# Running the row maxima of a causal attention six steps ahead of the scores instead of three

**Profile.** One profiled execution on the slowest core, in us unless ns is written; L12 is line 12 of the kernel. 1 busy time (PEld: TensorE's weight loads), 2 busy tenths in 40 slices (PEclk: granted clock), 3 DMA queues, 4 the chain that ended last, 5 costly groups with the idle time before them and its releaser, 6 DMA issues. The chain is left out here.

```text
span 1082.2 us, 15346 instructions
## 1 busy us (share of the span) xinstructions
PE 953.4 (88%) x5728; PEld 602.5 (56%) x5728; DVE 671.2 (62%) x1053; ACT 441.8 (41%) x626; POOL 195.8 (18%) x238
## 2 busy tenths in 40 slices
PE   3936799999999999999989985777999999999996
PEld 2523444444444444444444431676888888888886
DVE  7626666666765666656766631646765765666675
ACT  1110156556564556545655565231223223222221
POOL 7400011221111111121112211348500000000000
PEclk9875588888986898878888988868999999999998
DMA  5390003332122211322122002414200000000000
GB/s 161 117 204 30 17 13 74 76 67 52 31 51 52 61 35 38 62 52 46 28 61 52 24 21 78 119 45 125 65 2 19 0 0 19 0 0 19 0 0 19
DMA packets 42884, 52.26 MB, mean 48 GB/s; under 512 B 11024, under 2 KB 30480, under 8 KB 41744
## 3 DMA queue, kind: packets, MB, share of 16 engines
q1 hardware_dynamic: 42832, 51.55, 19.8%
HBM read 33.97 MB, written 17.56 MB: 48 GB/s over the span
## 5 line engine op out<-in xcount | busy, mean ns | idle before, releaser
L573 ACT ACTIVATE probs<-psum 128x1024 f32<-128x1024 f32 (+3 forms) x384 | 301.5, 813 | 265.5 <-PE psum L630 265.2
L674 DVE TENSOR_REDUCE max_parts<-psum 128x8 f32<-128x1024 f32 (+2 forms) x192 | 235.4, 1226 | 191.1 <-PE psum L605 191.0
L630 PE MATMUL psum<-qs,ks 64*128 64x512 f32 (+3 forms) x768 | 175.1, 454 | 34.6 <-DMA qs<-max_rows 32.5
L644 PE MATMUL psum<-probs,v_aug 128*32 128x512 f32 (+3 forms) x1536 | 189.2, 571 | 0.2 <-POOL probs L550 0.2
L630 PEld LDWEIGHTS psum<-qs,ks 64*128 64x128 f32 x768 | 85.9, 220 | 181.7 <-ACT probs L573 104.8
L550 POOL TENSOR_SCALAR_AFFINE_SELECT probs<-probs 128x512 f32<-128x512 f32 x128 | 81.2, 634 | 450.5 <-ACT probs L573 450.5
L957 ACT ACTIVATE mid<-psum 128x512 f32<-128x512 f32 x80 | 47.8, 597 | 244.2 <-PE psum L980 244.2
L681 DVE TENSOR_REDUCE max_parts<-psum 128x1 f32<-128x512 f32 x192 | 130.5, 680 | 0.0
L1068 DVE TENSOR_TENSOR mid<-mid,psum 128x512 f32<-128x512 f32 x80 | 54.9, 687 | 104.8 <-ACT mid L957 104.3
L605 PE MATMUL psum<-ku,qs 64*128 64x128 f32 (+2 forms) x704 | 114.9, 400 | 5.3 <-DVE max_parts L674 5.3
L599 PE MATMUL psum<-causal_r,ident_r 128*128 128x128 f32 (+2 forms) x256 | 76.6, 385 | 28.1 <-DVE ks L699 20.6
(11 more groups left out here) (125 smaller groups left out, 1011.1 us busy)
## 6 DMA issues: line engine op xcount, KB each, us to landing
qs<-q_parts SPq DMA_DIRECT2D x64, 128.0 KB, 4.5
y_sums<-y_sb SPq DMA_DIRECT2D x32, 256.0 KB, 2.0
wl_raw<-in_L_ffn_we_dram SPq DMA_DIRECT2D x36, 128.0 KB, 2.2
ku<-k_parts SPq DMA_DIRECT2D x32, 128.0 KB, 5.0
ks<-k_parts SPq DMA_DIRECT2D x32, 128.0 KB, 5.1
x_sb<-in_L_attn_x_dram SPq DMA_DIRECT2D x4, 512.0 KB, 7.3
q_parts<-w_hi SPq DMA_DIRECT2D x8, 256.0 KB
k_parts<-k_parts_sb SPq DMA_DIRECT2D x16, 128.0 KB
```

Of the source, the lines that this page charges most:

```text
L573: act.activation(probs[:, s % (LAG + 1), 2 * hh:2 * hh + 2, off:TT], psum[:, 2 * hh:2 * hh + 2, off:TT], ACT.Exp, scale=SCALE).then_inc(p_ ...
L630: last = pe.matmul(bank[2 * hh + hp][:, off:TT], ks[buf][rows, c * P:(c + 1) * P], qs[buf][rows, hh, half * TT + off:(half + 1) * TT], sta ...
L644: last = pe.matmul(bank[sum_bank][32 * h:32 * h + 32, off:TT], v_aug[:, group, c, :], probs[:, s % (LAG + 1), h, off:TT], start=(c == 0), ...
L674: dve.tensor_reduce(out=max_parts[:, :, h0:h1, slice(*tiles), slot], in_=psum[:, wide_bank:wide_bank + 2, :].rearrange("p a (s w) -> p (a ...
```

**Starting point.**

| what | value |
|---|---|
| time, median of 3 runs | 1063.87 us (1062.9 to 1075.25) |
| profiled execution | 1083.95 us, span of its instructions 1082.2 us |
| mean granted clock of TensorE | 0.862 |
| TensorE matmuls busy | 953.4 us (88%) |
| VectorE busy | 671.2 us (62%) |
| ScalarE busy | 441.8 us (41%) |
| GpSimd busy | 195.8 us (18%) |

**Reference program.**

```
q = (x @ wq) ...; k = (x @ wk) ...; v = (x @ wv) ...      # 32 heads of q, 8 of k and v
att = jnp.einsum('bhqd,bhkd->bhqk', q, k) / math.sqrt(HD)
att = jnp.where(mask[None, None, :, :], -jnp.inf, att)    # causal
att = jax.nn.softmax(att, axis=-1)
y = jnp.einsum('bhqk,bhkd->bhqd', att, v)
```

**Change tried.**

`AHEAD` goes from 3 to 6: eighteen pairs of maxima are issued before the first scores instead of fifteen, and in each step the pair issued is three further on, so that the last maxima of the next group go out in step 5 instead of step 8. GpSimd's split of the next group's maxima stands behind step `NSTEP - AHEAD + 1`, which is now 7, instead of behind step `NSTEP - AHEAD`, which was 9. Nothing else changes, and no instruction is added or removed.

```
-AHEAD = 3
+AHEAD = 6
...
-                        if s == NSTEP - AHEAD and group + 1 < GROUPS:
+                        if s == NSTEP - AHEAD + 1 and group + 1 < GROUPS:
                             split_rows(group + 1)
```

**Estimate beforehand.** The prediction took TensorE to be bound by 32.5 us of stalls on row maxima and the low clock behind them. Saving 85.2, less 7.0 lead-in and 3 handover, is 75.2; 1063.87 - 75.2 + 8.5 = 997 us, range 978 to 1041.

**After the run.** The kernel now needs 5.8% less time.

The changed kernel takes 1006.99 us, median of four runs (1006.09 to 1008.32), against 1069.56 us for the kernel before beside it. The ratio is 0.9416 with a 95% interval of 0.9338 to 0.9494: 5.8% faster. The forecast was 997 us and 0.88 for this sign. The profiled execution took 1008.32 us with a span of 1006.6; the working had given 1009 for it.

A forecast was written before the change was run, and what follows sets the result against it.

The forecast's parts named there:

- The stall goes whole: At group boundaries, TensorE's wait for row maxima, 2.11 us in group 4, vanishes, with 7.4 us of slack.
- The clock stays up: At group boundaries the granted clock no longer falls once the stall is gone; a group takes 28.75 us instead of 34.11.
- The reason that I gave from group 15: In group 15 TensorE is busy only 14.67 of 17 us, yet the clock is 1.00, so thin steps keep it up.
- group 0: Group 0 still begins at the low clock and keeps its 38.69 us less its stall of 2.75: 35.94.
- The lead-in: Before the first scores, 18 pairs of maxima run instead of 15, costing +7.0 us.
- Group 14: The last group issuing no next maxima lacks six pairs instead of three: 28.75 - 5.4 = 23.35 us.
- the handover term: In the loop, pairs meet other steps and TensorE may wait on VectorE: +3 us, bounds 7 gain to 14 more.
- From the profile to the median: Whole kernel: profile 20.1 us above the median, 8.5 of it assumed not there to gain: 1063.87 - 75.2 + 8.5 = 997.
- The second (VectorE as the pace): In the groups, the clock stays up but handovers to VectorE stretch a group to 31 us: 1028 us, chance 0.06.
- the fourth (the rows still late): At group boundaries, something in SyncE's order holds the rows; old time plus the lead-in, 1068 us, chance 0.05.
- the third, late stacks: In step 6, stack loads come too late, stalling TensorE x us in 14 groups: -28 + 14x, chance 0.03.
- The first: At group boundaries, the stall goes but the clock falls anyway because steps 10, 11, 0 are thin: 1039 us, chance 0.12.

The follow-up runs named there:

- edit 2: GpSimd's split of the next group's maxima moved behind step 7's turn, ahead of the mask of step 8; with AHEAD 6, as in the changed kernel, 1006.99 us.
- the first experiment: The kernel before with AHEAD left at 3 and only GpSimd's split moved, ahead of the mask of step 9: 999.89 us, ratio 0.9451.
- edit 1: AHEAD raised from 3 to 6 against the kernel before; with the split left behind the mask of step 9, 1146.12 us, ratio 1.0713.
- AHEAD 4: The changed kernel with AHEAD 4 instead of 6, the split still behind step 7's turn: 997.35 us, ratio 0.9407.
- the two kernels with the lead-in filled: Matmuls of constants added in the lead-in: to AHEAD 4 with the split early, 987.58 us; to the changed kernel (AHEAD 6), 992.89 us.
- the run with the shorter stall: The changed kernel with one more SyncE wait holding back the reads of the row maxima until step 11's first scores: 1034.54 us, ratio 0.9606.
- the second experiment: The changed kernel (AHEAD 6) with the split put back behind the mask of step 9: 1146.12 us, ratio 1.0713 to the kernel before.
- the two kernels with the stall filled: Six matmuls of constants ahead of the wait for the maxima: in the kernel before, 1030.02 us; in AHEAD 6 with the split late, 1046.05 us.

**Why the prediction was right, and where it was off.**

**The stall goes whole.** Right. The slack came out at 9.4 - 2.7 = 6.7 us, 7.4 predicted; the rows land as soon after step 5 as worked out, but the group's end is also sooner. The stack loads, now due in step 6, made TensorE wait nowhere. But I put the gain down to both edits and saw only half of their relation: the 2.34 us that POOL's order cost in group 4 was more than the stall itself, 2.11, so edit 2 in a form for AHEAD 3 would have done, as the first experiment shows, and edit 1 without edit 2 loses 7%.

**The clock stays up.** Right, and shown by filling the stall: of the 85.1 us that groups 1 to 14 gained, 52.7 are the clock, 27.7 the stalls, and 4.7 come with the order of AHEAD 6. The working had 82.4 for these fourteen groups: 29.8 (32.5 less the 2.75 ahead of group 1) for the stalls, 2.7 for the three pairs fewer in group 14, and what is left, 49.9, for the clock. The reason that I gave from group 15 was weaker than I took it for. In the changed kernel the clock fell there for a few microseconds, 0.93 in the window shown, with no stall in it; TensorE was busy for 20.71 of 24.1 us, where the groups before it have 98.6%. Thin steps aren't harmless in themselves. The clock fell in group 15 of AHEAD 4 too, behind a stall of only 0.16 us, and not at all there in the two kernels with the lead-in filled. The sign that I gave, a clock of 1.00 from the middle of group 0 to group 15, held at neither end.

The Trainium skill, "TensorE: Matmul & The Clock Gate", section "Why this matters for your kernels", ties the fall to long idle gaps. The prediction calls the gap that it names longer than any stall here; that isn't so of the last one, 3.76 us ahead of group 15. The other 14 are 1.62 to 2.95 us, shorter than that gap, and the clock fell with each of them; in the run with the shorter stall one of 1.20 us sufficed once and one of 1.27 did not. So the runs disagree with it as a limit, and agree that idleness can bring the fall. The Trainium skill, same page, section "HAM oscillation — how this bites in real kernels", prices time at the lower level at half of itself; group 4 before, 34.11 less 2.11 of stall against 28.54 in the first experiment, lost 3.5 us in some 10, and group 12 of the shorter stall lost 40.1 - 29.3 = 10.8 us in 27 (40.0 x 0.34 / 0.5). The half is an upper end here.

**The terms of the sum.** A full group: 28.75 predicted, 28.44 measured. The lead-in: +6.98 predicted; the first scores came 7.97 later, of which 0.97 was there before it began (the first group's transpose starts at 119.51 instead of 118.54), so 7.0. Group 14: 23.35 predicted, 24.82 measured. The term that was mis-sized is group 0: 35.94 predicted, 40.13 measured (172.79 - 132.66). I had carried over its old time less the stall; but with AHEAD 6 the low clock lasts longer into the group, 29.9 us instead of 19.7. Its first five steps, all at the low clock in both, are hardly longer: 18.9 us against 18.3. The low stretches of the kernel before and of the changed kernel, from the first scores on:

```profile
124.70:144.30 19.60, 18.61 (x82) 9.50 (x81) 10.94 (x13) 8.57 (x12) 4.35 (x5) 0.50 0.04 11
```

```profile
132.70:162.50 29.80, 29.08 (x129) 14.52 (x127) 15.44 (x19) 13.66 (x17) 4.82 (x7) 0.50 0.04 12
```

The three other traces with AHEAD 6 and a bare lead-in have 29.7 to 31.0 us there, those with AHEAD 3 or 4 have 10.2 to 20.7. So it goes with AHEAD 6; why the clock comes back later there isn't shown. For groups 1 to 13, 28.44 against 28.75 is 4 us less than worked out, where the handover term had put +3. TensorE's weight loads do wait more on VectorE than before, but no full group took longer than worked out for it. These errors cancel: 433.0 + 3 predicted for the fifteen groups, 434.6 measured.

**From the profile to the median.** This step failed. I took 20.1 us off the profile and gave back 8.5; the changed kernel's median, 1007, is the time of its profile, and the forecast of 997 was 10 us low. So the whole of the 20.1 us, and not 8.5, was something that the changed kernel doesn't have. The kernel before scatters, from 1055 to 1088 us over all batches, with the longer runs at the lower mean clock (1055.49 at 0.894, 1087.82 at 0.860). That the clock stays down longer behind the stalls in some runs than in others fits this, and inside the one trace groups 1 to 13 do differ, from 32.6 to 38.4 us; but no second trace of the kernel before shows it. The changed kernel, with no fall in groups 1 to 14, spreads over 2.2 us. Stalls aren't the only source of scatter, though: the split alone spreads over 12.4 us (995.93 at a mean clock of 0.937 to 1008.28 at 0.917), and AHEAD 6 with the lead-in filled over 13.1 (987.93 at 0.956 to 1000.98 at 0.942), though both run groups 1 to 14 at 1.00 in their profiled executions, the fastest of their runs. Had I taken the whole 20.1 us as this spread, the forecast would have been 1009.

**The rivals.** The second (VectorE as the pace) and the fourth (the rows still late) show in no group; the third, late stacks, neither. The first is excluded for groups 1 to 14 by the window at 1.00. The price of the fourth was wrong: rows still late with AHEAD 6 is the second experiment, and that isn't the old time plus the lead-in, 1068 us and within 2%, but a ratio of 1.0713. I had taken it that late rows would cost no more than before, and the longer stretches at the low clock came on top. Its chance of 0.05 belonged to the slower side.

**What to carry to other kernels.**

A short, regular stall of TensorE can cost more in the clock behind it than in itself: read the granted clock of the stretch after the stall, and price a step from rows at either level. Before moving work further ahead, look along the dependent path for an instruction that waits in another engine's queue behind something it doesn't need; here one place in GpSimd's order did what three more steps of lead did, without the lead's price. Late maxima with more lead ran 7% slower than with less, so a lead that doesn't remove the stall can be worse than none. The kernel with such stalls scattered over 32 us and the changed one over 2, so don't project one profile's distance from the median onto another kernel.

**What the runs showed of the hardware.**

The clock's fall behind a stall has no sharp limit in the stall's length. At the boundaries ahead of groups 1 to 14 (in group 15 the clock fell once without any stall), bare stalls of 1.62 us and more were followed by it in 30 cases of 30: 14 in the kernel before, 14 in AHEAD alone, one in each of the two kernels with the stall filled. Bare stalls of 0.73 to 1.27 us were followed by it once in the 14 of the shorter stall. Matmuls on constants that nobody reads, 1.67 us of them in a stall, held the clock as useful ones do, where the bare rest was 1.20 us or less. And about the same stalls cost differently with another order of the work behind them: 33.7 us of them made the clock 0.79 over the loop with AHEAD 6, where 32.5 made it 0.84 with AHEAD 3. Why is open. That TensorE and VectorE wait for each other at the low clock doesn't explain it: in the low stretch of group 6 shown above TensorE was busy for all of the 30.00 us.
